# Routing weights by DRAM and DMA instead of selection matmuls, and a third PSUM bank for expert products

**Profiler page.** The page is one execution under the profiler, slowest core; times in us unless marked ns, Lnnn a source line. Parts: engine busy times, 40 slices in busy tenths (PEclk is TensorE's granted clock), DMA queues, the critical chain, the costliest instruction groups (busy, mean ns, idle before and its releaser), DMA issues.

```text
span 621.8 us, 25485 instructions
## 1 busy us (share of the span) xinstructions
PE 564.3 (91%) x10539; PEld 517.4 (83%) x10540; DVE 403.0 (65%) x1705; ACT 263.1 (42%) x1177; POOL 258.6 (42%) x459
## 2 busy tenths in 40 slices
PE   7899986665679999999999999999999999799997
PEld 5798975554557999998899999998998998789996
DVE  4767646656634778666667776766676765665554
ACT  4455446444532454444334444444344443333332
POOL 0234236675760424624524146344341454533332
PEclk8655555555558999999899999979899999999999
DMA  8323323323210001000100010001000000000000
GB/s 322 129 92 117 104 96 103 88 86 102 63 36 3 3 4 37 4 3 3 36 4 20 3 37 4 4 3 36 3 3 29 3 4 2 1 1 19 1 1 17
DMA packets 12724, 25.25 MB, mean 41 GB/s; under 512 B 1984, under 2 KB 5184, under 8 KB 12480
## 3 DMA queue, kind: packets, MB, share of 16 engines
q1 hardware_dynamic: 12176, 22.83, 11.4%
q10 hardware_dynamic: 432, 0.79, 0.4%
HBM read 19.82 MB, written 3.80 MB: 38 GB/s over the span
## 4 chain that ended last, share of the span: by engine, by line
PE 73%; DVE 12%; ACT 6%; issue 4%; POOL 3%; DMA 1%; POOLq 0%; SPq 0%; DVEq 0%; ACTq 0%
PE bM L565 20%; PE bR L457 13%; PE bZ L457 11%; PE bO L592 9%; PE bN L465 7%; DVE h L847 4%; PE bM L439 2%; ACT steps L660 2%; DVE h L850 2%; ACT h_mul L657 1%; PE bC L575 1%; PE bA L513 1%; PE bO L439 1%; DMA wf<-in_w_ih 1%; PE bC L439 1%
## 5 line engine op out<-in xcount | busy, mean ns | idle before, releaser
L457 PE MATMUL bR<-h,whh_hi 128*128 128x16 f16 x2048 | 150.1, 175 | 43.3 <-DVE h L847 37.1
L457 PEld LDWEIGHTS bR<-h,whh_hi 128*128 128x128 f16 x2048 | 111.7, 99 | 70.7 <-DVE h L847 55.4
L1143 POOL TENSOR_TENSOR act_lo<-act,act_hi 128x256 fp32r<-128x256 f32 x100 | 74.2, 743 | 118.5 <-ACT act_hi L722 118.4
L655 ACT ACTIVATE n_mul<-bR 128x8 f32<-128x8 f32 x256 | 46.2, 181 | 171.7 <-PE bR L457 170.6
L457 PE MATMUL bZ<-h,whh_hi 128*128 128x16 f16 x2048 | 117.6, 172 | 0.0
L565 PE MATMUL bM<-xc_hi,w_hi 128*128 128x256 f32 x400 | 104.1, 299 | 5.1 <-DVE act L1007 5.0
L565 PE MATMUL bM<-xc_lo,w_hi 128*128 128x256 f32 x400 | 102.9, 294 | 0.1
L565 PE MATMUL bM<-xc_hi,w_lo 128*128 128x256 f32 x400 | 102.3, 295 | 0.0
L827 DVE TENSOR_TENSOR_SCAN n_sum<-n_mul,bN 128x24 f32<-128x24 f32 x256 | 51.3, 200 | 73.9 <-ACT n_mul L655 71.7
L847 DVE TENSOR_TENSOR_SCAN h<-h_mul,steps 128x24 f16<-128x24 f32 x256 | 62.5, 244 | 56.2 <-ACT steps L660 55.8
L457 PEld LDWEIGHTS bZ<-h,whh_hi 128*128 128x128 f16 x2048 | 98.7, 99 | 0.0
(11 more groups left out here) (201 smaller groups left out, 1248.8 us busy)
## 6 DMA issues: line engine op xcount, KB each, us to landing
stage<-in_w SPq DMA_DIRECT2D x37, 256.0 KB, 2.8
gi_scratch<-gis SPq DMA_DIRECT2D x7, 384.0 KB, 3.5
gi<-gi_scratch SPq DMA_DIRECT2D x7, 384.0 KB, 3.0
wgf<-in_wgT SPq DMA_DIRECT2D x1, 1408.0 KB, 10.3
xt<-in_xtok SPq DMA_DIRECT2D x8, 128.0 KB, 3.2
out<-x SPq DMA_DIRECT2D x8, 128.0 KB, 1.8
whf<-in_w_hh ACTq DMA_DIRECT2D x1, 768.0 KB, 4.6
wf<-in_w_ih SPq DMA_DIRECT2D x2, 384.0 KB, 6.7
```

The lines of the kernel that those rows point to most:

```text
L457: mm = e.matmul(wide(sums, slot, c), wt[:, k, g * D + c * P:g * D + (c + 1) * P], h16[:, part, 12 * k + 2:12 * k + 12:3].rearrange("p (w b ...
L655: e.activation(n_mul[:, :, 2], flat(R[:, slot, :, :]), ACT.Sigmoid, scale=1 / WS).then_inc(S["r_done"], 1)
L1143: e.tensor_tensor(act_lo[:, c % 2, :], act[:, c % 3, :], act_hi[:, c % 2, :].bitcast(F32), ALU.subtract).then_inc(S["m_lo"], 1)
```

**Timings so far.**

| what | value |
|---|---|
| time, median of 3 (range) | 620.68 us (618.07 to 624.24) |
| profiled execution: its time, span in the trace | 623.57 us, 621.8 us |
| mean granted TensorE clock | 0.848 of full speed |
| TensorE busy (matmul) | 564.3 us, 91% |
| VectorE, ScalarE, GpSimd busy | 403.0, 263.1, 258.6 us |
| last recurrent step's hidden state written (VectorE, L847, start) | 514.9 us |
| last tile's router logits (TensorE, L540, start) | 555.1 us |
| chain that ended last, TensorE's share | 73% |

**Task.**

```python
def cell(h, x):                       # 256 steps, one after the other
    r = sigmoid(i_r + h_r); z = sigmoid(i_z + h_z)
    n = tanh(i_n + r * h_n)
    return (1 - z) * n + z * h
x = x + attn(gru(cond, x))            # bitlinear, gate * sigmoid(gate) * up, bitlinear
scores = softmax(conv(x) @ gate_w.T)  # [tokens, 16]
topk_w, topk_ids = top_k(scores, 6);  topk_w = topk_w / (topk_w.sum(-1) + 1e-20)
c = weights by token and expert       # zero where an expert is not chosen
out = x + shared(conv(x)) + sum over e of c[:, e] * (silu(g_e) * u_e) @ w2_e.T
```

**Modification.** The transposed weights of a block, now fp32, are stored to DRAM (16 rows of 256 tokens) and loaded from there, each expert's row broadcast to the partitions of its features, into a ring of 4 SBUF tiles `wt`, two loads for a chunk on the queue of SyncE. The plan has a load slot `w` for each routed chunk, and `a` comes at least three slots after it. The selection matmuls, their matrix `selb` and the three-part split on GpSimd go; the router's chain is one slot shorter. The bank `bC` becomes a third bank of products.

```diff
-R_LOG, ..., R_C3, R_CT = 0, 0, 1, 2, 3, 4, 5, 6, 7, 8, 9, 11
+R_LOG, ..., R_C, R_CT = 0, 0, 1, 2, 3, 4, 5, 6, 7, 8, 9, 10
+WR, WR_AFTER = 4, 3
...
-        if pairs and done("u", pairs[0], t - 1) and t > BLOCK_AT[pairs[0] // NF] + R_CT:
-            c = pairs[0]
-            if c % NF == NSH or done("a", c - 1, t):
-                todo.append(Piece("c", pairs.pop(0), 0))
-                at["c"][c] = at["c"][c + 1] = t
-                credit -= 512
...
-            if g and not (t > BLOCK_AT[g.chunk // NF] and done("t2", g.chunk - 2, t)):
+            if g and not (t > BLOCK_AT[g.chunk // NF] and done("t2", g.chunk - 3, t)):
...
+        for _ in range(2):
+            c = queue["w"][0] if queue["w"] else None
+            i = NR * (c // NF) + c % NF - NSH - WR if c is not None else 0
+            if c is not None and t > BLOCK_AT[c // NF] + R_CT and (i < 0 or done("a", routed[i], t)):
+                at["w"][queue["w"].pop(0)] = t
...
-                     if done(after, c, t + 1) and (name != "a" or done("c", c, t + 1))]
+                     if done(after, c, t + 1) and (name != "a" or done("w", c, t + 1 - WR_AFTER))]
...
-        bM = [pb("bM0", [P, 512], F32), pb("bM1", [P, 512], F32)]
-        bC = pb("bC", [P, 512], F32)
+        bM = [pb(f"bM{k}", [P, 512], F32) for k in range(3)]
...
+        def halves(c):
+            first = P * (c % NF - NSH)
+            cut = -first % EI
+            cut = cut if 0 < cut < P else P // 2
+            return [(first // EI, 0, cut), ((first + cut) // EI, cut, P)]
...
+            def weights(c):
+                i = routed(c)
+                if i >= WR:
+                    e.wait_ge(S["m_a"], i - WR + 1)
+                for ex, lo, hi in halves(c):
+                    e.dma_start(wt[lo:hi, i % WR, :], c_dram[c // NF, ex:ex + 1, :].broadcast_to([hi - lo, BLOCK])).then_inc(S[f"w_in{i % WR}"], 16)
+            for t in range(BLOCK_AT[0], SLOTS + 1):
+                for m in range(4, TILES + 1):
+                    if t == STEPS * (m - 1) + LOAD_AT:
+                        loads(m, gru=m < TILES)
+                for B in range(BLOCKS):
+                    if t == BLOCK_AT[B] + R_CT:
+                        e.wait_ge(S["r_cT_act"], B + 1)
+                        e.dma_start(c_dram[B], cT[:, :]).then_inc(S["c_out"], 16)
+                        e.wait_ge(S["c_out"], 16 * (B + 1))
+                for c in chunks_at(t, "w"):
+                    weights(c)
+                for B in chunks_at(t - 1, "result"):
+                    result(B)
...
-                    if part == 0 and c >= 2:
-                        e.wait_ge(S["m_t2"], c - 1)
+                    if part == 0 and c >= 3:
+                        e.wait_ge(S["m_t2"], c - 2)
...
-                        mm = e.matmul(bC[:, 256 * d:256 * d + 256], selb[:, (j + d - NSH) * P:(j + d - NSH + 1) * P], cT[:, :],
-                                      start=True, stop=True)
...
-                    e.wait_ge(S["m_c"], routed(c) // 2 + 1)
+                    e.wait_ge(S[f"w_in{i % WR}"], 32 * (i // WR + 1))
                     e.wait_ge(S["m_t2"], c + 1)
-                    e.tensor_tensor(act[:, c % 3, :], bC[:, 256 * d:256 * d + 256], act[:, c % 3, :], ALU.mult).then_inc(S["m_a"], 1)
+                    e.tensor_tensor(act[:, c % 3, :], act[:, c % 3, :], wt[:, i % WR, :], ALU.mult).then_inc(S["m_a"], 1)
```

More of the change, by code:

```diff
@@ L49 @@
 TILE_AT = [LAST if n == TILES - 1 else CLOSE if n % 2 else WIDE for n in range(TILES)]
-R_LOG, R_DIFF, R_SIG, R_EXP, R_SUM, R_P, R_TOP, R_SIX, R_REP, R_SEL, R_C3, R_CT = 0, 0, 1, 2, 3, 4, 5, 6, 7, 8, 9, 11
+R_LOG, R_DIFF, R_SIG, R_EXP, R_SUM, R_P, R_TOP, R_SIX, R_REP, R_SEL, R_C, R_CT = 0, 0, 1, 2, 3, 4, 5, 6, 7, 8, 9, 10
 BLOCK_AT = [STEPS * (2 * B + 2) + TILE_AT[2 * B + 1].halo + 1 for B in range(BLOCKS)]
@@ L74, in attn_vector @@
 def attn_vector(t):
-    ops = sum(.5 for at in BLOCK_AT if R_DIFF <= t - at <= R_C3)
+    ops = sum(.5 for at in BLOCK_AT if R_DIFF <= t - at <= R_C)
     for n in range(TILES):
@@ L93, in expert_plan @@
     never = 10 ** 6
-    pe, at = {}, {name: {} for name in ("u", "o", "c", "sig", "t", "t2", "a", "split", "result")}
+    pe, at = {}, {name: {} for name in ("u", "o", "w", "sig", "t", "t2", "a", "split", "result")}
     done = lambda name, c, t: c < 0 or at[name].get(c, never) < t
@@ L97, in expert_plan @@
     outs = [Piece("o", c, part) for c in range(CHUNKS) for part in range(3)]
-    pairs = [NF * B + NSH + 2 * p for B in range(BLOCKS) for p in range(NR // 2)]
-    queue = {name: [c for c in range(CHUNKS) if name != "a" or c % NF >= NSH] for name in ("sig", "t", "t2", "a", "split")}
+    routed = [c for c in range(CHUNKS) if c % NF >= NSH]
+    queue = {name: [c for c in range(CHUNKS) if name not in ("w", "a") or c % NF >= NSH] for name in ("w", "sig", "t", "t2", "a", "split")}
     is_fat = lambda t: FAT_EVERY and t < T and (t - BLOCK_AT[0]) % FAT_EVERY == FAT_EVERY // 2
@@ L172 @@
 GI_AT = 3
+LOAD_AT = 20
 Q_ABS, Q_SUM, Q_RED, Q_CLIP, Q_INV, Q_DIV, Q_TERN = 0, 6, 7, 8, 9, 10, 11
@@ L176, with adaln_kernel @@
 SS2, AM2, O4 = 17, 20, 23
-LINK1, LINK2, LINKR = 7, 8, 3
-def adaln_kernel(nc, xT, xtok, w_ih, w_hh, condT, b_ih, b_hh, wgT, wdT, ng, nd, gwT, w13, w2, sel, idf, idb, out):
+LINK1, LINK2 = 7, 8
+def adaln_kernel(nc, xT, xtok, w_ih, w_hh, condT, b_ih, b_hh, wgT, wdT, ng, nd, gwT, w13, w2, idf, idb, out):
     ctx = ExitStack()
@@ L195, in adaln_kernel @@
         identf, identb = sb("identf", [P, P], F32), sb("identb", [P, P], BF16)
-        selb = sb("selb", [P, ROWS], BF16)
         ng_b, nd_b = sb("ng_b", [P, D], F32), sb("nd_b", [P, FF], F32)
@@ L227, in adaln_kernel @@
         xc_hi = sb("xc_hi", [P, 2, NC, BLOCK], F32R)
-        cT = sb("cT", [P, BLOCK], BF16)
-        c3 = sb("c3", [P, 2, P], BF16)
+        cp = sb("cp", [P, 2, P], F32)
+        cT = sb("cT", [E, BLOCK], F32)
+        wt = sb("wt", [P, WR, BLOCK], F32)
         rt = sb("rt", [P, 8, 2, E + 2], F32)
@@ L283, in adaln_kernel @@
         bA16 = bA[:, :].bitcast(BF16)
-        bC16 = bC[:, :].bitcast(BF16)
-        gi_banks = (bM[0], bM[1], bC, bO)
+        gi_banks = (*bM, bO)
         gi_dram = nc.dram_tensor("gi_scratch", [TILES + 1, P, STEPS * 24], F32, kind="Internal").ap()
+        c_dram = nc.dram_tensor("c_scratch", [BLOCKS, E, BLOCK], F32, kind="Internal").ap()
         names = """ld_bias ld_whh ld_x ld_const ld_quant x_split w_split x_hi w_hi gi_pe gi_ev gi_out gi_in0 gi_in1 gi_used
@@ L297, in adaln_kernel @@
             xt_in0 xt_in1 sm_link r_link
-            r_log r_max r_d r_sig r_e r_inv r_sum r_isum r_p r_m8 r_m8set r_rep r_chosen r_csum r_guard r_icsum r_c r_c3 r_cT r_cT_act
-            m_g m_u m_c m_sig m_t m_t2 m_a m_hi m_lo m_o y_done y_out""".split()
+            r_log r_max r_d r_sig r_e r_inv r_sum r_isum r_p r_m8 r_m8set r_rep r_chosen r_csum r_guard r_icsum r_c r_cT r_cT_act c_out
+            m_g m_u w_in0 w_in1 w_in2 w_in3 m_sig m_t m_t2 m_a m_hi m_lo m_o y_done y_out""".split()
         S = {n: sem(n) for n in names}
@@ L351, in _ @@
             e.dma_start(identb[:, :], idb).then_inc(S["ld_const"], 16)
-            e.dma_start(selb[:, :], sel).then_inc(S["ld_const"], 16)
             e.dma_start(gw[:, :, :], gwT).then_inc(S["ld_const"], 16)
@@ L543, in router @@
                 if q == R_CT:
-                    e.wait_ge(S["r_c3"], B + 1)
+                    e.wait_ge(S["r_c"], B + 1)
                     if B < BLOCKS - 1:
@@ L547, in router @@
                     for t in range(2):
-                        mm = e.transpose(bA16[:, t * P:(t + 1) * P], c3[:, t, :], identb[:, :])
+                        mm = e.transpose(bA[:, t * P:(t + 1) * P], cp[:, t, :], identf[:, :])
                     mm.then_inc(S["r_cT"], 1)
@@ L561, in experts @@
                         e.wait_ge(S["xlo_pool"], B + 1)
-                    if part == 0 and c >= 2:
-                        e.wait_ge(S["m_t2"], c - 1)
+                    if part == 0 and c >= 3:
+                        e.wait_ge(S["m_t2"], c - 2)
                     wt, xp = ((w13_hi, xc_hi), (w13_lo, xc_hi), (w13_hi, xc_lo))[i // NC]
-                    mm = e.matmul(bM[c % 2][:, 256 * g:256 * g + 256], wt[:, f, g, i % NC, :], xp[:, xb, i % NC, :],
+                    mm = e.matmul(bM[c % 3][:, 256 * g:256 * g + 256], wt[:, f, g, i % NC, :], xp[:, xb, i % NC, :],
                                   start=(i == 0), stop=(i == 5))
@@ L568, in experts @@
                         mm.then_inc(S["m_u" if g else "m_g"], 1)
[L569 to L574, removed]
-                        mm = e.matmul(bC[:, 256 * d:256 * d + 256], selb[:, (j + d - NSH) * P:(j + d - NSH + 1) * P], cT[:, :],
-                                      start=True, stop=True)
-                    mm.then_inc(S["m_c"], 1)
                 if kind == "fill":
@@ L600, in rest @@
                 if t == STEPS:
-                    e.wait_ge(S["ld_const"], 96)
+                    e.wait_ge(S["ld_const"], 80)
                 if gi_piece(t):
```

(29 more changed lines are left out.)

**Outcome.** Slower: a run takes 1.7% more time than it did.

| what | before | after |
|---|---|---|
| time, median (range) | 622.46 us (618.07 to 624.99) | 636.81 us (629.12 to 643.66) |
| ratio, 95% interval | 1 | 1.0174 (1.0118 to 1.023) |
| profiled execution: its time, span | 623.57, 621.8 us | 629.12, 627.2 us |
| mean granted clock of that execution | 0.848 | 0.843 |
| last recurrent step's hidden state (start) | 514.9 us | 522.5 us |

The change makes the kernel slower by 1.7%. The ratio leaves out one disturbed execution (643.66 us), which is in the median and the range. The profiled execution is the fastest of after; two others took 636.7 and 636.9 us at a mean granted clock of 0.829. So the trace shows 5.5 us of the loss (623.57 to 629.12); what the other executions lost beyond that no trace shows.

What follows compares the result with a forecast made beforehand. The prediction took block 3 of the experts, gated by the last tile's router logits and then filling TensorE, to set the end. Gains of 2.6 + 4.5 + 2.5 = 9.6 us, against a mostly covered load stall, gave 611 us, range 602 to 621.

Steps and rivals of the forecast that it cites:

- a step keeps its length and the gain appears after the last one: In the recurrent steps: the planner fills freed TensorE columns with expert work, so steps get no shorter; gain comes afterwards.
- The expected gain of 9.6 us (2.6 + 4.5 + 2.5): Block 3's dropped selection matmuls 2.6 us, last tile's chain sooner at the gate 4.5, block 2's output matmuls moved ahead 2.5.
- 4.5 us sooner: After the last step: third product bank and less expert work between its operations bring the last tile's chain sooner to the gate.
- 2.6 us of selection matmuls: Block 3, behind the gate: 22 selection matmuls removed at about 0.12 us each, 2.6 us off the end.
- 2.5 us of block 2's output work: Around the gate: 2.5 us of block 2's output matmuls move ahead of it.
- stall block 3 once, at most 2 us, mostly covered: Before block 3's first weighted chunk: one load stall of at most 2 us, mostly covered by products in the third bank.
- The way to the other side: At the gate: TensorE waits, clock falls, block 3 costs 10 us more, about 629 us; slower by over 1% got 0.13.

**Why the prediction was wrong.**

The forecast was 611 us, range 602 to 621, by 9.6 us of gain; measured were 636.81 us, and the kernel is 1.7% slower than before.

**The step that failed: "a step keeps its length and the gain appears after the last one."** The steps became 7.6 us longer (last one at 522.5 us, before at 514.9). The router's chain, one slot shorter in the diff, has no term in the prediction's sum. It moves the transposes of the routing weights into the slot in which VectorE reads the next tile's states from the same PSUM bank `bA` to make the product `hw`, and TensorE, with the transposes first in its queue, waits 1.4 to 1.8 us in each of three steps, 4.7 us in all; behind two of these waits the granted clock was at half for 3.5 and 6.7 us. This is the main cause of the outcome: the kernel before with nothing but that slot moved took 634.33 us, ratio 1.0173, as much as the whole change lost (1.0174). The changed kernel with the slot put back took 628.29 us, 1.0053. How much of the loss is wait and how much clock is shown only in part: with the slot moved alone the steps around the three waits lost about 11 us for 4.5 us of waiting, but the kernel before, too, was at half clock for some 14 us of its steps without such a wait. The Trainium skill, in "TensorE: Matmul & The Clock Gate", section "Step-by-step: what each phase is for", says that matmuls stay in program order and only weight loads are pulled ahead. The trace agrees: in the first wait, of 1.50 us, no matmul from behind the transposes started, and with the transposes put behind the slot's expert work the waits fell from 4.7 to 1.7 us.

**The expected gain of 9.6 us (2.6 + 4.5 + 2.5).** Less of it came even where the collision plays no part. The gate below is the point at which the last tile's router logits are done; block 3, the last 256 tokens of the experts, can start only then.

- The last tile's chain was to reach the logits 4.5 us sooner. From the last step to the logits it took 38.6 us instead of 40.2, 1.6 us less. With the third bank TensorE's waits for products behind the steps shrank from 4.6 to 0.6 us, but waits for the two parts into which the activations are split took their place: after the change the output matmuls waited 4.7 us for the high and 2.4 us for the low part from 522 us to the end.
- Block 3 was to lose 2.6 us of selection matmuls and 2.5 us of block 2's output work. From the logits to the end it took 66.1 us instead of 66.7. Two costs ate the rest. The plan has next to no expert work left ahead of the logits, so TensorE ran dry and the clock was at half from 560 to 567 us; filling that gap with unread matmuls (with the slot put back) kept the clock at full and took 2.2 us off block 3. And the loads cost 3.4 us there: without them block 3 took 63.9 us, 2.8 less than before the change, although the clock still fell.
- The loads were to stall block 3 once, at most 2 us, mostly covered. The landing was sized rightly (2.7 us in the median for 64 KB; the prediction took 3.2 from a 128 KB load), but not what lies ahead of it: 1.44 us for the store and, by the third product, 2.7 us for five issues in a row on one queue. With the slot put back VectorE waited 3.1, 0.3 and 1.2 us for block 3's first three weighted products. Leaving the loads out took this kernel from 628.29 to 618.33 us, 10 us. Only 3.4 us of that are shown at block 3, and part of the rest was there before the first load.

**The way to the other side** was named: the backlog of earlier blocks ends early, TensorE waits for the gate and its clock falls. It did fall there, but it was sized at 10 us and cost about 2 (the 2.2 us of the filled gap); it was not the main part of what made the kernel slower.

What the dropped matmuls and the third bank are worth can be read from the kernel with the slot put back and without loads: 618.33 us beside 623.08 for the kernel before, 4.8 us less, half of the forecast (its ratio, 0.9896 to 0.9966, leaves 2 to 6.5 us).

**What to carry to other kernels.**

When a plan shifts an operation by one slot, look up what else lives in the slot it lands in: which buffer it overwrites, who reads it there and how late, and what stands behind it in the same in-order queue. A wait of 1.4 to 1.8 us inside a serial loop was paid in full each time, and mostly paid again in clock. Work taken off TensorE ahead of a gate is no gain if it only leaves the engine dry there; and a path through DRAM is to be counted from the store's start, with every issue that stands in line, not by one load's landing.

**What the runs showed of the hardware.**

- In the changed kernel, idle stretches of TensorE of 1.5 and 1.8 us were followed at once by 3.5 and 6.7 us at half of the clock; one of 1.4 us was not. In the kernel before with the slot moved alone, stretches of 1.5, 1.6 and 1.4 us were all followed by a fall, within 1.7 us of their end, for 3.4, 10.2 and 6.8 us. And in the kernel before the clock fell three times in the steps with no wait of TensorE above 0.7 us. So in these runs the length of an idle stretch alone does not tell whether the clock falls.
- The same instructions in the steps ran at a mean clock of 0.96 in one kernel's execution and 0.98 in another's, and the last step came at 520.5 and 515.3 us.
- Each broadcast load issued on SyncE's queue held it for 0.42 to 0.60 us in the chain, so five in a row took 2.7 us, as long as the median 64 KB load took to land (2.7 us).
